# Normaliser of linear attention: product with the key sum and row sum as one VectorE operation per head

**Profiler page.** One profiled execution on the slowest core, in us unless ns is written; L12 is line 12 of the kernel. 1 busy time (PEld: TensorE's weight loads), 2 busy tenths in 40 slices (PEclk: granted clock), 3 DMA queues, 4 the chain that ended last, 5 costly groups with the idle time before them and its releaser, 6 DMA issues. The chain is left out here.

```text
span 2055.9 us, 26948 instructions
## 1 busy us (share of the span) xinstructions
PE 1787.9 (87%) x8617; PEld 1473.8 (72%) x8617; DVE 1255.2 (61%) x2482; ACT 684.6 (33%) x1192; POOL 811.0 (39%) x649
## 2 busy tenths in 40 slices
PE   5877779997899998899998898942899969999996
PEld 4656668876788786677787676831799958888875
DVE  4444436565567666657657666452678846666666
ACT  2332323332332233333223332210455534333331
POOL 1223322225324325423415426143677743444443
PEclk9999889998999999999999999975899989999998
DMA  5345577435555544445545475310899961232222
GB/s 167 135 149 198 200 275 269 175 140 191 193 197 183 188 159 161 157 168 215 180 167 184 168 260 167 120 48 23 288 326 318 319 231 51 80 95 83 65 67 82
DMA packets 137951, 351.69 MB, mean 171 GB/s; under 512 B 26462, under 2 KB 37614, under 8 KB 126328
## 3 DMA queue, kind: packets, MB, share of 16 engines
q1 hardware_dynamic: 108664, 321.68, 44.6%
q10 hardware_dynamic: 8704, 16.78, 2.1%
q0 software_dynamic: 20480, 11.94, 2.1%
HBM read 254.53 MB, written 151.00 MB: 197 GB/s over the span
## 5 line engine op out<-in xcount | busy, mean ns | idle before, releaser
L452 POOL TENSOR_TENSOR a_q_exp<-a_sq,a_ksum 128x512 f32<-128x512 f32 x128 | 164.6, 1286 | 598.0 <-DVE a_sq L745 598.0
L66 PE MATMUL a_out_ps<-a_mo,a_st 128*128 128x512 f32 x512 | 214.1, 418 | 21.8 <-DVE a_st L763 21.7
L68 PE MATMUL a_out_ps<-a_mo,a_st 128*128 128x512 f32 x512 | 208.7, 408 | 0.0
L67 PE MATMUL a_out_ps<-a_mo,a_st 128*128 128x512 f32 x512 | 208.6, 407 | 0.0
L66 PE MATMUL a_q_ps<-a_wq,a_xq 128*128 128x512 f32 x512 | 203.4, 397 | 3.7 <-POOL a_wq L439 3.7
L67 PE MATMUL a_q_ps<-a_wq,a_xq 128*128 128x512 f32 x512 | 202.5, 395 | 0.0
L68 PE MATMUL a_q_ps<-a_wq,a_xq 128*128 128x512 f32 x512 | 201.8, 394 | 0.0
L1579 POOL DMA_INDIRECT s_got<-expert_rows,s_slot x128 | 148.4, 1159 | 116.1 <-DVE s_slot L1738 59.4
L751 DVE TENSOR_REDUCE a_norm<-a_q_exp 128x4 f32<-128x512 f32 x128 | 87.7, 685 | 151.4 <-POOL a_q_exp L452 151.4
L578 ACT ACTIVATE a_q_exp<-a_q_ps 128x512 f32<-128x512 f32 x128 | 76.5, 597 | 264.9 <-PE a_q_ps L68 253.0
L745 DVE SCALAR_TENSOR_TENSOR a_sq<-a_q_exp,a_sq 128x512 f32<-128x512 f32 x128 | 88.0, 687 | 89.0 <-ACT a_sq L580 88.5
(11 more groups left out here) (236 smaller groups left out, 4609.4 us busy)
## 6 DMA issues: line engine op xcount, KB each, us to landing
a_wq<-wq_split SPq DMA_DIRECT2D x56, 1024.0 KB, 6.9
kv_wo_split<-a_mo SPq DMA_DIRECT2D x16, 1536.0 KB, 5.6
a_mo<-kv_wo_split SPq DMA_DIRECT2D x16, 1536.0 KB, 8.2
x_turned_split<-a_xt SPq DMA_DIRECT2D x32, 512.0 KB, 2.9
a_xq<-x_turned_split SPq DMA_DIRECT2D x32, 512.0 KB, 5.3
a_raw<-in_wo SPq DMA_DIRECT2D x64, 256.0 KB, 5.2
slot_rows<-a_x_res SPq DMA_DIRECT2D x8, 2048.0 KB, 12.6
e_x_in<-slot_rows SPq DMA_DIRECT2D x32, 512.0 KB, 6.1
```

The source lines that it names most:

```text
L66: pe.matmul(out, lhs[0], rhs[0], start=first, stop=False, skip_group_check=True)
L67: pe.matmul(out, lhs[0], rhs[1], start=False, stop=False, skip_group_check=True)
L68: return pe.matmul(out, lhs[1], rhs[0], start=False, stop=last, skip_group_check=True)
L452: pool.tensor_tensor(tokens(q_exp[:, :]), tokens(sq[:, s % 2, :]), ksum[:, b % 2, g * D:(g + 1) * D].rearrange("p (a d) -> p a d", a=1).to ...
```

**Timings so far.**

- time, median of 3 runs: 2052.11 us (2049.19 to 2053.46)
- profiled execution: time, span: 2057.65 us, 2055.9 us
- granted TensorE clock, mean of the span: 0.938
- PE busy: 1787.9 us, 87%
- DVE busy: 1255.2 us, 61%
- ACT busy: 684.6 us, 33%
- POOL busy: 811.0 us, 39%

**Computes.**

```python
sq, sk = elu(q) + 1, elu(k) + 1
kv = einsum('bhsd,bhse->bhde', sk, v)
qkv = einsum('bhsd,bhde->bhse', sq, kv)
k_sum = sk.sum(axis=2)
norm = einsum('bhsd,bhd->bhs', sq, k_sum)      # one number per token and head
attn = qkv / (norm[..., None] + 1e-6)
out = attn.transpose(0, 2, 1, 3).reshape(b, s, H * D) @ Wo.T
```

**Modification.** One GpSimd product of 128 x 512 and one VectorE sum over each head are replaced by four VectorE operations, one for each head: product of `sq` and the key sum over 128 x 128, with the sum of the row written to `norm` by the same instruction (`accum_out`). The product itself is still written to `q_exp`. The semaphore of the GpSimd product is gone; who waited for it waits for a VectorE one.

```diff
-            def products(s):
-                b = s // (2 * G * TPC)
-                pool.wait_ge(d_sq, s + 1)
-                pool.wait_ge(a_ks, b + 1)
-                g = s // TPC % G
-                pool.tensor_tensor(tokens(q_exp[:, :]), tokens(sq[:, s % 2, :]),
-                                   ksum[:, b % 2, g * D:(g + 1) * D].rearrange("p (a d) -> p a d", a=1).to_broadcast(
-                                       [P, HPG, D]), ALU.mult).then_inc(p_prod, 1)
...
-                if live(s):
-                    products(s)
...
                 if b >= 2:
-                    act.wait_ge(p_prod, 2 * G * TPC * (b - 1))
+                    act.wait_ge(d_sqn, 2 * G * TPC * (b - 1))
                 act.activation(ksum[:, b % 2, :], ka_ps[:, :], ACT.Copy).then_inc(a_ks, 1)
...
             def normal(s):
-                dve.wait_ge(p_prod, s + 1)
+                b, g = s // (2 * G * TPC), s // TPC % G
+                dve.wait_ge(d_sq, s + 1)
+                dve.wait_ge(a_ks, b + 1)
                 dve.wait_ge(d_sqn, s)
-                dve.tensor_reduce(norm[:, :], tokens(q_exp[:, :]), AX.X, ALU.add).then_inc(d_rn, 1)
+                for j in range(HPG):
+                    at = slice(j * D, (j + 1) * D)
+                    last = dve.scalar_tensor_tensor(out=q_exp[:, at], in0=sq[:, s % 2, at], scalar=1.0,
+                                                    in1=ksum[:, b % 2, g * D:(g + 1) * D], op0=ALU.mult,
+                                                    op1=ALU.mult, accum_out=norm[:, j:j + 1])
+                last.then_inc(d_rn, 1)
                 dve.wait_ge(d_rn, 3 * s + 1)
                 dve.tensor_scalar(norm[:, :], norm[:, :], NORM_EPS, None, ALU.add).then_inc(d_rn, 1)
```

More of the change, by code:

```diff
@@ L177, in phase_attention @@
         t_m, a_mh, d_ml = sem("t_m"), sem("a_mh"), sem("d_ml")
-        t_q, t_wqs, a_q, d_sq, p_prod = sem("t_q"), sem("t_wqs"), sem("a_q"), sem("d_sq"), sem("p_prod")
+        t_q, t_wqs, a_q, d_sq = sem("t_q"), sem("t_wqs"), sem("a_q"), sem("d_sq")
         t_bq, st_bq, d_bias, d_rn, d_sqn, t_tr, a_th, d_tl = sem("t_bq"), sem("st_bq"), sem("d_bias"), sem("d_rn"), sem("d_sqn"), sem("t_tr"), sem("a_th"), sem("d_tl")
```

**Estimate beforehand.** TensorE was taken as busy most of the attention stage, so only its waits behind VectorE's normaliser counted. Gains of 24 + 3 - 5 = 22 us gave 2030 us, with 8 in 10 between 2008 and 2050.

**Outcome.** The kernel now needs 1.5% less time.

The changed kernel takes 2022.1 us (2019.6 to 2025.3, 4 runs) against 2051.1 us (2049.2 to 2053.5, 4 runs) before: ratio 0.985, 95% interval 0.9821 to 0.9879, 29 us faster. The profiled execution took 2025.3 us, with a span of 2023.5 us.

The account below looks back on a forecast made before the run.

Parts of the forecast that it names:

- 34 waits of TensorE behind VectorE: Attention stage: 14 waits for a_st, 5 for a_mo, perhaps 15 unnamed, each 0.7 us shorter, 24 us together.
- 3 us more from a free GpSimd: VectorE in the attention stage: a free GpSimd delays its operations less, estimated at 3 us on the path.
- 5 us given back to other waits: TensorE in the attention stage: some waits turn into waits for weights or for ScalarE, taking about 5 us back.
- The price of the four operations: VectorE's normaliser: four 128x128 products with sums take at most 1.17 us if the sum costs nothing.
- the shortening: VectorE's chain in each of the 128 slots: 0.7 us shorter, 90 us over the stage, mostly under matmuls.
- The fear that they would cost 2.0 us: VectorE's normaliser: accumulating form costs 500 ns or more each, time about 2065 us; slower by over 0.2% given 0.09.
- TensorE's wait for the low half of the turned queries (a_st): TensorE in the attention stage: 21.7 us of waits, 14 of them, each to shrink by 0.7 us.
- The waits without a named releaser, before the weight products (a_ka_ps), and those for a_mo: TensorE in the attention stage: perhaps 15 unnamed waits and 5 for a_mo, each to shrink by 0.7 us.

**Why the prediction was right, and where its sum was not.**

**The main cause.** The kernel became 29 us faster (2051.1 to 2022.1) because the product left GpSimd, not because product and sum were fused: with two plain VectorE operations, a product and a sum, it took 2028.0 us against 2055.1 before. The product's 1.29 us had stood in two in-order lists. In VectorE's list, where the engine stood and waited for it, it held up the scaling of the queries and, behind that, the low half of the turned queries (a_st), for which TensorE waited; the time from the making of the positive queries (sq) to the reciprocal fell from 2.64 to 1.82 us in a slot (one tile of 128 tokens for four heads), and TensorE's wait for a_st from 21.7 to 3.4 us. In GpSimd's list it stood, behind a wait for VectorE, ahead of the splits of weights, the powers and the scatters. VectorE's side alone takes the whole gain back: with the four operations done twice and GpSimd left free, so that only VectorE's chain was longer, by 1.03 us, the kernel took 2055.6 us. GpSimd's side is shown less cleanly. With unused work of the product's size on GpSimd, for which nobody waits, the kernel took 2059.8 us, but that work also stretched VectorE's operations, and the chain was 2.37 us. With the same work started only behind the chain nothing was stretched, and the kernel took 2081.4 us, but there the work held GpSimd's list up for longer than the product had. So a load on GpSimd can cost as much as the whole gain without an instruction that waits for it, and how the 29 us divide between the two lists stays open.

**Direction and size.** The prediction said 2030 us, 22 us faster, from 34 waits of TensorE behind VectorE that would each get 0.7 us shorter (24 us), with 3 us more from a free GpSimd and 5 us given back to other waits. The direction and the mechanism on VectorE's side held, and 29 us lies in its range. That the sum came near in size is in part luck: it had one term at half of its size, one of 14 us that gave nothing, and one of 15 us missing.

**The price of the four operations** was put at up to 1.17 us a slot, from a 128x128 operation of 292 ns. (The prediction calls that row a product; it is the addition of a bias to the scores, of the same shape.) Alone, the four follow each other every 0.21 us and take 0.94 us with the reads of the accumulator; over all slots, the stretched ones among them, the mean is 1.15 us. That step held, and so did the shortening: 0.7 us predicted, 0.82 measured. The fear that they would cost 2.0 us did not come true.

**TensorE's wait for the low half of the turned queries (a_st)** was to give 14 x 0.7, 9.8 us. It gave 18.3. In the last chunk of 512 tokens TensorE has neither keys nor weight products to hide VectorE's chain: 8 of the 14 waits, 13.6 us, were there, and 2 of 3.4 us are left. The chain also got shorter there than elsewhere, from 2.61 to 1.30 us. With the change in the last chunk alone (16 of 128 slots) the kernel was already 14 us faster, 2040.3 against 2054.7. That one late chain also delays the next, as the queries pass through the same engines again, is likely but not shown.

**The waits without a named releaser, before the weight products (a_ka_ps), and those for a_mo** were to give 20 x 0.7, 14 us. They gave nothing: the unnamed ones went from 48.8 to 48.5 us, those for a_mo from 12.8 to 16.1. This is the step of the sum that failed. The trace of the kernel before shows what the unnamed ones hang on. Each of the 16 ends 0.10 us after GpSimd has made the low half of a piece of the output weights (a_wo). In 12 of them, 40.2 of the 48.8 us, that work followed at once on ScalarE's copy of the high half, and the copy had waited for the transfer of the piece (a_raw). One of them (timeline):

```profile
468.81 0.63 ACT L560 ACTIVATE a_wo<-a_raw 128x512 fp32r<-128x512 f32 x1 [1.61 <-DMA a_raw<-in_wo]
469.52 1.26 POOL L444 TENSOR_TENSOR a_wo<-a_raw,a_wo 128x512 fp32r<-128x512 f32 x1 [1.90 <-ACT a_wo L560]
470.88 0.77 PE L66 MATMUL a_ka_ps<-a_wo,a_kv_h 128*128 128x512 f32 x1 [4.31 <-issue]
```

A shorter normaliser did not take that wait away: in the kernel after, the 12 of this kind make 41.3 us. In only 3 of the 16, 6.0 us, had GpSimd's list kept the work waiting. In the run in which GpSimd's extra work waited for the end of the chain it was 13 of 17, and 55.1 of the 69.7 us. The 5 us that were to come back as other waits are small: 3.3 us more for a_mo, 0.6 us more behind the low halves of the weights that the profile names.

**TensorE's speed was missing from the sum.** Its busy time in the attention fell by 15 us, from 1133.1 to 1118.3, with the same matmuls. Behind a gap of 2.6 us in the kernel before, the granted clock was 0.50 (1.2 GHz) for 3.1 us, and matmuls started 0.42 us apart instead of 0.23. This agrees with the Trainium skill, TensorE: Matmul & The Clock Gate, "Part 1: The HAM clock gate", by which the array's clock is halved after idling. Of the single 128x512 matmuls of the stage, 201 lasted over 0.6 us before and 161 after; 40 x (0.42 - 0.23) makes about 8 us of the 15, an estimate from those rows. The rest of the 15 us is not traced to single rows.

**A free GpSimd was to delay VectorE less,** which was put at 3 us. The small addition behind the sums (the constant added to `norm`) did fall, from 315 to 221 ns, but the new operations took that back: their median is 285 ns and their mean 339, which makes 28 us over the 512 of them. The long ones lie beside GpSimd's work, as here in the kernel after (timeline: start us, us, instruction):

```profile
525.12 1.45 POOL L434 TENSOR_TENSOR a_sk_l<-a_sk,a_sk_h 128x512 fp32r<-128x512 f32 x1 [9.20 <-ACT a_sk_h L522]
525.46 1.26 DVE L744 SCALAR_TENSOR_TENSOR a_q_exp<-a_sq,a_ksum 128x128 f32<-128x128 f32 x1
526.65 0.08 DVE L744 DVE_READ_ACCUMULATOR a_q_exp<-a_sq,a_ksum 128x1 f32 x1
```

The VectorE operation ends 0.15 us behind GpSimd's, 1.26 us instead of 0.29. That agrees with the Trainium skill, SBUF — State Buffer, "Who interferes with whom": a VectorE instruction with two inputs in SBUF and a GpSimd instruction that reads SBUF exclude each other, and the later one waits for the whole of the earlier. Stretching is not needed for a slow kernel, though: with the unused GpSimd work moved behind the chain, the operations were at 287 ns and the kernel at 2081.4 us.

**The theory formed after the result, that only the length of VectorE's chain counts, fell too.** That last run had the shortest chain, 1.58 us, and the longest time. With a GpSimd write of one number in the product's place, so that its queue and its crossings between the engines are there but not its time, the kernel took 2033.9 us, some 10 us more than the changed kernel (about 2024 beside those runs), and 21 us less than the kernel before (2054.7).

**What to carry to other kernels.**

A helper operation handed to another engine stands in that engine's in-order list as well as in the chain of the one that waits for it; ask of both lists what stands behind it, and count its full duration, two crossings and its queue against what the waiting engine would need for it. Look for the stage in which the bound engine has the least other work: there a shortened chain shows most, and nearly half of this gain came from an eighth of the slots. Waits without a named releaser should get no share of a gain until something ties them to the changed operation; looking at what ended just before them, engine by engine, can do that (here a transfer of weights), and gaps of the matmul engine should be priced with the slow matmuls behind them.

**What the runs showed of the hardware.**

- A VectorE product of 128x128 float32 with `accum_out` leaves a record of 285 ns (median) and a read of the accumulator of 80 ns; four in a row start 0.21 us apart.
- A VectorE operation of two SBUF inputs beside a GpSimd subtraction of 128x512 lasted until that ended, 1.26 us instead of 0.29. In the kernel after, 28 of the 512 took over 0.5 us; all of them overlap such a subtraction, and none overlaps only an indirect DMA.
- Behind one gap of 2.6 us TensorE ran at a granted clock of 0.50 for 3.1 us of matmuls, and then at 1.00.
